# Cross-attention of 16 batches: one instruction order per engine over all units, all low halves of P on GpSimd

## The diff under test

One string per engine (`PE_PROGRAM`, `ACT_PROGRAM`, `DVE_PROGRAM`, `POOL_PROGRAM`) now gives the order of all units of the cross-attention, over all 16 batches, in place of steps and slots; its middle part covers two batches and is repeated six times. All low halves of P are made by GpSimd, except in the last batch, where nine of 13 stay with VectorE. VectorE makes the two halves of the negated maximum with reductions instead of a copy and a subtraction, and `attended` reads the weighed sums from PSUM directly and has two reductions, without ScalarE's copy and VectorE's sum of two SBUF tensors. In the head, the second half of the query (`Q`) comes after the first projection unit, VectorE casts the weights to bf16 in place of ScalarE, the normalised rows have eight places in place of four, and a projection waits for the part of `clow` that it reads. The loops of the rounds behind the attention are written out. The load of the bias column moves to another queue.

```diff
-KV_SLOTS = [[0, 1], [2, 3], [8, 9], [4, 5], [6], [10, 7], [], [11], [12], [13], [], [], [14]]
-M_COUNT = [0, 0, 0, 3, 1, 2, 2, 4, 4, 3, 2, 2, 3]
-M_SLOTS = [list(range(sum(M_COUNT[:k]), sum(M_COUNT[:k + 1]))) for k in range(NCH)]
-
-
-
-PE_ORDER, PE_FIRST = '0mKm1mwWKm', 'K0RmmKm1wKWm'
-DVE_ORDER, DVE_FIRST = 'mpammKmK', 'KmapmKKmm'
-ACT_ORDER, ACT_FIRST = '0K1K', 'KR0K1K'
-LOW_AT = [0, 0, 0, 4]
-SHIFT_SLOT = 10
-SHIFT_POS = [M_SLOTS[SHIFT_SLOT][0], NM - 1]
+KV_ORDER = [0, 1, 2, 3, 4, 5, 6, 8, 9, 7, 10, 11, 12, 13, 14]
+KV_POS = {u: n for n, u in enumerate(KV_ORDER)}
+FIRST_V = next(u for u in KV_ORDER if u >= KUNITS)
+SHIFT_POS = [21, NM - 1]
...
+PE_PROGRAM = [
+    ("KQKKKKKKKmmKmmKmmKmmKmKmmKmKmmmKmmmKmmKmKmmmKmmsKmKmmKmsmsKmsmsKwmsswKmmsswwmwsKmmsswwmKmsmswmwsKmsm"
+     "swKmswmswmKmmswswmmKmmswswmKswsKmwwswKsswKswswKswsKmmwswKmmswswKmswKmmswswm", 1),
+    ("KmmswswmKmmswswmKmswmsKmwsmwKmmswswmKmmswswKmmswsKmwswKmswwKmwwKsswKmmsswwmKmsswwmKsmswKmmsswwmKmmss"
+     "wwmKmsmswmwsKmsmwsKmwsmwKmmswswmKmmswswmKmmswsKwwsKmswwKsswwKsswKmmswswmKmswswmKsmwsKmmwsw", 6),
+    ("KmmswswmKmmswswmKmswmsKmwsmwKmmswswmKmmswswKmmswsKmwswKmswwKmwwKsswKmmsswwmKmsswwmKsmswKmmsswwmKmmss"
+     "wwmKmsmswmwsKmsmwsKmwsmwsmwwwmsmswwmswmwsmswmsmswwmwwsswswssswwsswwsswwsswwswswswwssswwswswwswssswws"
+     "wwwwww", 1),
+]
+ACT_PROGRAM = [
+    ("KQKKqqKqqKqKqqKqKqqKKqqKKKKKKKKKRKeKKRKeeKeeKeeKeeeKeeKeeeKeeKeeKReeKeeKeKReeKeeKeeK", 1),
+    ("eeKeKeeKeKeeKeeKeeKeeKeKeeKReeKeKeeKeKRKeeeeKKeeKeeKeeKeeKeeeKeeKeKeeRKeeKeKeeKReKeeKe", 6),
+    ("eeKeKeeKeKeeKeeKeeKeeKeKeeKReeKeKeeKeKRKeeeeKKeeKeeKeeKeeKeeeKeeKeeeReeeeeeReeeeeeeeeeeeeeeeeeeeeeee"
+     "e", 1),
+]
+DVE_PROGRAM = [
+    ("KQKKKKKKmmKmmKKmmmKmmKmKmmKKmmmmKmmmKmmKKmmmKmmKKmmKmmKmKmmKmmmKmmmKmmmKmmKmmmKmmmKmmKKKKKmmaKmKmmKm"
+     "Km", 1),
+    ("mmKmmmKmmmKmmKmmKmmmKmKmKmmKKKmmaKmmKmKmmKmmmKmmmKmmmKmmKmmKmmKmmmKmKKKKmmaKmmKmKmmK", 6),
+    ("mmKmmmKmmmKmmKmmKmmmKmKmKmmKKKmmaKmmKmKmmKmmmKmmmKmmmKmmKmmmmmmmmapppppppppa", 1),
+]
+POOL_PROGRAM = [
+    ("ccccccccpppppppppppcppppc", 1),
+    ("pcppcppppppppcccppcpppppppppcppcpp", 6),
+    ("pcppcppppppppppppppppppppppppp", 1),
+]
+
+
+def program(parts):
+
+    return "".join(letters * times for letters, times in parts)
...
+GPS_CHUNKS, LAST_GPS = list(range(NCH)), [0, 3, 6, 9]
+GPS_LOW = [(b, k) for b in BATCHES for k in range(NCH) if k in (GPS_CHUNKS if b < B - 1 else LAST_GPS)]
+DVE_LOW = [(b, k) for b in BATCHES for k in range(NCH) if (b, k) not in GPS_LOW]
...
-        negmax = sb("negmax", [P, HP])
-        mparts = sb("mparts", [P, HP, 2], bf16)
-        osb2 = sb("osb", [P, 2, 4 * OW])
-        osb = osb2[:, :, :].rearrange("p a (h c) -> p (a h) c", c=OW)
-        osum = sb("osum", [P, HP, 2 * DH])
-        orec = sb("orec", [P, HP])
+        mcell = sb("mcell", [P, HP, 3])
+        mhalves = mcell[:, :, :].rearrange("p h c -> p (h c)").bitcast(bf16).rearrange("p (h c) -> p h c", c=6)
+        mparts = mhalves[:, :, 3::2]
+        oparts = sb("oparts", [P, 2, 4, 64])
+        orec = sb("orec", [P, 2, 4])
...
-        h0 = prob[1][:, :].rearrange("p (t n) -> p t n", n=D)
+        h0 = [prob[1][:, t * D:(t + 1) * D] for t in range(HALF)]
+        h0 += [plow[t // 2][:, :].bitcast(f32)[:, t % 2 * D:(t % 2 + 1) * D] for t in range(TILES - HALF)]
...
+            contexts = iter([(b, quarter) for b in BATCHES[1:] for quarter in range(4)])
+            chunks = iter(GPS_LOW)
+            for letter in program(POOL_PROGRAM):
+                if letter == "c":
+                    low_context(*next(contexts))
+                if letter == "p":
+                    low_prob(*next(chunks))
...
+            def query(half):
+
+                for t in range(HALF * half, HALF * half + HALF):
+                    pe.wait_ge(h0_rdy, t + 1)
+                    if t >= 2:
+                        pe.wait_ge(h0T_rdy, t - 1)
+                    for k in range(KT):
...
+                pe.wait_ge(clow_done, 4 * b + low_quarters(u))
...
+            projections = iter([(b, u) for b in BATCHES for u in KV_ORDER])
+            fronts = iter([(b, m) for b in BATCHES for m in FRONT])
+            scores = iter([(b, h) for b in BATCHES for h in range(2 * NCH)])
+            weighings = iter([(b, k, half) for b in BATCHES for k in range(NCH) for half in range(2)])
+            for letter in program(PE_PROGRAM):
+                if letter == "Q":
+                    query(1)
+                if letter == "K":
+                    project(*next(projections))
+                if letter == "m":
+                    b, m = next(fronts)
+                    if m < MUNITS:
+                        max_scores(b, m)
+                    else:
+                        shift_rows(b, m - MUNITS)
+                if letter == "s":
+                    score_half(*next(scores))
+                if letter == "w":
+                    weigh(*next(weighings))
...
-            act.wait_ge(ld_w, 32)
-            for n in range(2):
-                nc.scalar.copy(w_hi[n][:, :, :], w_f[n][:, :, :]).then_inc(w_rdy, 1)
...
+            dve.wait_ge(ld_w, 32)
+            for n in range(2):
+                nc.vector.tensor_copy(w_hi[n][:, :, :], w_f[n][:, :, :]).then_inc(w_rdy, 1)
+            for t in range(TILES):
+                if t % HALF == 0:
+                    dve.wait_ge(rs0_rdy, t // HALF + 1)
+                nc.vector.tensor_scalar(h0[t], x_all[:, t * D:(t + 1) * D], mv0[:, t, 0:1], rs0[:, t:t + 1],
+                                        ALU.subtract, ALU.mult).then_inc(h0_rdy, 1)
+            dve.wait_ge(ld_b, 16)
+            link(nc.vector.tensor_scalar_mul(bq4[:, :], bcol[:, 0, :], DH ** -0.5))
+            dve.wait_ge(ld_c, 16)
+            nc.vector.tensor_copy(ident_bf[:, :], ident)
...
+            def shift(b, half):
 
                 hps = slice(4 * half, 4 * half + 4)
-                wait(dve, m_free, step, MUNITS, (half + 1) * (MUNITS // 2))
-                if half == 0:
-                    wait(dve, shift_done, step, 2, 0)
-                nc.vector.tensor_reduce(negmax[:, hps], maxes[:, hps, :], AX.X, ALU.max, negate=True).then_inc(max_done, 1)
-                wait(dve, max_done, step, 4, 2 * half + 1)
-                nc.vector.tensor_copy(mparts[:, hps, 0], negmax[:, hps]).then_inc(max_done, 1)
-                wait(dve, max_done, step, 4, 2 * half + 2)
-                nc.vector.tensor_tensor(mparts[:, hps, 1], negmax[:, hps], mparts[:, hps, 0], ALU.subtract)\
+                dve.wait_ge(m_free, MUNITS * b + (half + 1) * (MUNITS // 2))
+                wait(dve, shift_done, 2 * b + half - 1)
+                nc.vector.tensor_reduce(mcell[:, hps, 0], maxes[:, hps, :], AX.X, ALU.max)
+                nc.vector.tensor_reduce(mhalves[:, hps, 3], maxes[:, hps, :], AX.X, ALU.max, negate=True)\
+                    .then_inc(max_done, 1)
+                dve.wait_ge(max_done, 2 * b + half + 1)
+                nc.vector.tensor_reduce(mcell[:, hps, 2], mcell[:, hps, 0:2], AX.X, ALU.add, negate=True)\
                     .then_inc(shift_ready, 1)
 
-            def attended(step):
-
-                wait(dve, out_copied, step, 1, -1)
-                nc.vector.reciprocal(orec[:, :], osb[:, :, 64])
-                nc.vector.tensor_tensor(osum[:, :, :], osb[:, :, 0:32], osb[:, :, 32:64], ALU.add).then_inc(out_summed, 1)
-                wait(dve, out_summed, step, 1, -1)
-                col = step.half(-1) * D
-                rows = slice(64 * step.par, 64 * step.par + 64)
+            def attended(b):
+
+                dve.wait_ge(pv_done, NCH * (b + 1))
+                rows = ps_out[:, :, 0:4 * OW].rearrange("p a (h c) -> p a h c", c=OW)
+                nc.vector.reciprocal(orec[:, :, :], rows[:, :, :, 64]).then_inc(out_inverse, 1)
+                dve.wait_ge(out_inverse, b + 1)
+                nc.vector.tensor_tensor(oparts[:, :, :, :], rows[:, :, :, 0:64],
+                                        orec[:, :, :].unsqueeze(3).to_broadcast([P, 2, 4, 64]), ALU.mult)\
+                    .then_inc(out_read, 1)
+                dve.wait_ge(out_read, b + 1)
+                col = b // 2 * D
+                parts = oparts[:, :, :, :].rearrange("p a h (q j d) -> p (a h) j d q", q=2, j=2)
                 for j in range(2):
-                    half = slice(64 * j, 64 * j + 64)
-                    dst = att_all[rows, bass.ds(col, D)] if step.i is not None else att_all[rows, col:col + D]
-                    nc.vector.tensor_tensor(dst.rearrange("p (h j d) -> p h j d", h=HP, j=2)[:, :, j, :],
-                                            osum[half, :, j * DH:(j + 1) * DH],
-                                            orec[half, :].unsqueeze(2).to_broadcast([64, HP, DH]), ALU.mult)\
-                        .then_inc(att_done, 1)
-
-            def steps(step):
-                for k in range(NCH):
-                    ms = list(M_SLOTS[k]) if step.front else []
-                    kv = list(KV_SLOTS[k]) if step.front else []
```

(141 more changed lines are left out.)

215 lines of the change are left out of this document (93 added, 122 removed).

## The computation

```python
def _L0_xattn_ref(Q, K, V, Wq, bq, Wk, bk, Wv, bv, Wo, bo):
    B, S, _ = Q.shape
    def proj(x, W, b):
        return (x @ W.T + b).reshape(B, -1, H, D_K).transpose(0, 2, 1, 3)
    q, k, v = proj(Q, Wq, bq), proj(K, Wk, bk), proj(V, Wv, bv)
    scores = jnp.einsum('bhqd,bhkd->bhqk', q, k) / jnp.sqrt(jnp.float32(D_K))
    attn = jax.nn.softmax(scores, axis=-1)
    ctx = jnp.einsum('bhqk,bhkd->bhqd', attn, v)
    return ctx.transpose(0, 2, 1, 3).reshape(B, S, H * D_K) @ Wo.T + bo

x = x + _L0_xattn_ref(_layernorm(x), ctx_1024, ctx_1024, ...)
x = x + _L0_attn_ref(_layernorm(x), ...)
x = x + _L0_ffn_ref(_layernorm(x), ...)
```

## The kernel as it stood

| | us |
|---|---|
| median of three runs (912.35 to 913.10) | 913.04 |
| profiled execution, its own time | 913.35 |
| its span in the profile | 911.6 |
| TensorE busy (matmuls) | 775.6 (85%) |
| VectorE busy | 709.1 (78%) |
| ScalarE busy | 438.4 (48%) |
| GpSimd busy | 461.3 (51%) |

### Its profile

The page is one execution under the profiler, slowest core; times in us unless marked ns, Lnnn a source line. Parts: engine busy times, 40 slices in busy tenths (PEclk is TensorE's granted clock), DMA queues, the critical chain, the costliest instruction groups (busy, mean ns, idle before and its releaser), DMA issues.

```text
span 911.6 us, 21239 instructions
## 1 busy us (share of the span) xinstructions
PE 775.6 (85%) x8600; PEld 532.9 (58%) x8600; DVE 709.1 (78%) x1335; ACT 438.4 (48%) x843; POOL 461.3 (51%) x294
## 2 busy tenths in 40 slices
PE   2779998999899899989998998999887577888887
PEld 1336675667576666667676676667566344445443
DVE  3687887878787777879787887888786688888774
ACT  2325665566556556556555665566556122222220
POOL 2603776566485757566574766566273703030210
PEclk9899999999999999999999999999998677989797
DMA  4774433433433433433442443443241000000000
GB/s 162 240 183 136 135 89 105 110 118 74 136 95 108 125 87 120 95 118 74 136 128 64 136 97 106 100 122 70 64 112 38 0 1 1 13 0 12 0 12 12
DMA packets 37378, 80.52 MB, mean 88 GB/s; under 512 B 7532, under 2 KB 19076, under 8 KB 37284
## 3 DMA queue, kind: packets, MB, share of 16 engines
q1 hardware_dynamic: 29080, 72.79, 29.0%
q10 hardware_dynamic: 7696, 4.35, 1.9%
q0 software_dynamic: 512, 2.11, 0.7%
HBM read 35.49 MB, written 4.19 MB: 44 GB/s over the span
## 4 chain that ended last, share of the span: by engine, by line
PE 53%; DVE 32%; ACT 5%; issue 4%; DMA 3%; SPq 1%; POOL 1%; ACTq 0%; DVEq 0%
PE ps_kv L585 12%; PE ps_kv L576 9%; DVE maxes L1052 9%; PE ps_out L654 7%; PE ps_front L600 7%; PE ps_score L632 6%; DVE mparts L1065 4%; DVE kstack L1108 3%; DVE klow L1035 3%; DMA kstack<-khigh 2%; DVE vstack L1042 2%; DVE kstack L1230 2%; ACT khigh L863 1%; PE ps_front L617 1%; PE ps_score L714 1%
## 5 line engine op out<-in xcount | busy, mean ns | idle before, releaser
L481 POOL TENSOR_TENSOR plow<-prob 128x1024 bf16<-128x1024 f32 (+1 forms) x154 | 290.0, 1895 | 177.6 <-ACT prob L883 137.2
L1052 DVE TENSOR_REDUCE maxes<-ps_front 128x1 f32<-128x512 f32 (+1 forms) x416 | 262.8, 665 | 36.4 <-PE ps_front L600 34.7
L883 ACT ACTIVATE prob<-ps_score 128x512 f32<-128x512 f32 (+1 forms) x416 | 245.1, 598 | 62.6 <-PE ps_score L632 29.5
L632 PE MATMUL ps_score<-qstack,kstack 98*128 98x128 bf16 (+1 forms) x1664 | 161.9, 221 | 10.2 <-ACT prob L883 9.2
L600 PE MATMUL ps_front<-kstack,qstack 96*128 96x512 bf16 (+1 forms) x512 | 151.1, 337 | 19.7 <-DVE maxes L1052 12.3
L443 POOL TENSOR_TENSOR clow<-cbuf 128x801 bf16<-128x801 f32 x64 | 117.9, 1865 | 83.3 <-DMA cbuf<-in_ctxT 81.3
L632 PEld LDWEIGHTS ps_score<-qstack,kstack 98*128 98x128 bf16 (+1 forms) x1664 | 119.8, 99 | 59.1 <-ACT prob L883 11.6
L654 PE MATMUL ps_out<-vstack,prob 128*128 128x65 bf16 (+1 forms) x1664 | 132.3, 195 | 2.5 <-POOL plow L481 1.2
L654 PE MATMUL ps_out<-vstack,plow 128*128 128x65 bf16 (+1 forms) x1664 | 131.5, 193 | 0.0
L585 PE MATMUL ps_kv<-w_hi,cbuf 128*128 128x256 bf16 (+1 forms) x416 | 115.6, 278 | 12.7 <-DVE klow L1035 12.7
L654 PEld LDWEIGHTS ps_out<-vstack,prob 128*128 128x128 bf16 (+1 forms) x1664 | 117.3, 98 | 4.0 <-DVE plow L1022 1.8
(11 more groups left out here) (187 smaller groups left out, 991.0 us busy)
## 6 DMA issues: line engine op xcount, KB each, us to landing
cbuf<-in_ctxT SPq DMA_DIRECT2D x16, 1601.0 KB, 7.1
kstack<-khigh SPq DMA_DIRECT2D x256, 100.1 KB, 2.2
kstack<-klow SPq DMA_DIRECT2D x128, 100.1 KB, 2.2
q_stacked<-kstack ACTq DMA_DIRECT2D x12, 256.0 KB, 4.8
qstack<-q_stacked SPq DMA_DIRECT2D x15, 192.0 KB, 6.9
cbuf<-in_weT SPq DMA_DIRECT2D x2, 1024.0 KB, 6.6
out<-vstack SPq DMA_DIRECT2D x8, 128.0 KB, 1.7
wqkv_sb<-in_wqkv POOLq DMA_DIRECT2D x1, 768.0 KB, 5.2
```

The costliest lines, as they stand in the source:

```text
L481: nc.gpsimd.tensor_tensor(plow[slot][0:n, :], prob[slot][0:n, :], p_high(slot, 0, HP * P)[0:n], ALU.subtract).then_inc(plow_gps, 1)
L632: mm = nc.tensor.matmul(ps_score[0:nn, S_BANK[h], j * P:(j + 1) * P], kstack[par][0:98, hp, n0:n0 + nn], qstack[par][0:98, q_at(hp), :], s ...
L883: nc.scalar.activation(prob[slot][0:nn, e * 512:e * 512 + 512], ps_score[0:nn, S_BANK[h], :], ACT.Exp)\
L1052: nc.vector.reduce_max(maxes[:, hp:hp + len(unit), n], ps[:, 0:len(unit) * nn].rearrange("p (h k) -> p h k", k=nn), AX.X).then_inc(m_free, 1)
```

## Timing with the edit

Run time went down by 6.9%.

The kernel after takes 849.99 us (848.5 to 854.05) where the one before takes 913.07 us on the same chip: a ratio of 0.9313 with a 95% interval of 0.9277 to 0.9348, 63 us less. The execution profiled took 849.75 us; its span is 847.9 us.

A forecast was written before the change was run, and what follows sets the result against it. No engine was full; fixed slots and hand-overs between engines bound the kernel. Period 39 us, head about 6, filling and draining 6 and written-out rounds about 2 summed to 53 us, 913 to 860 us, range 836 to 890.

The forecast's parts named there:

- the casts of the maximum: Between the last maximum and TensorE's shift rows: two contended casts of 1.28 us, most of 2.5 us a batch off VectorE.
- VectorE's three low halves of P: In each batch, three operations of 1.38 us were to leave VectorE, 4.1 us a batch.
- The size of the period's fall: In the 16-batch pipeline: period from 39.2 to 36.6 us, 2.6 less, 39 us over 15 intervals.
- TensorE's own work: In each batch: about 80,000 columns at 0.43 ns, so about 34 us, with 5 us lost to waits.
- 32.4 us a batch: GpSimd's load in each batch after taking the low halves of P, still under TensorE's 34 us.
- The way to the other side: In the pipeline: GpSimd becomes the engine all wait for, period 40.5 us, about 925 us; chance of slower 0.08.
- Head and filling: Before the first projections, about 6 us earlier; filling and draining of the pipeline at the shorter period, another 6.
- writing their loops out: In the rounds behind the attention: written-out loops were to save about 2 us.

## Review

### Why the prediction was right in its total and wrong in two of its terms

**The main cause of the gain** is the period, the mean of the 15 intervals between the ends of two batches: 39.2 us before and 34.5 us after, 70.4 us in all. In the middle, from the third batch to the 13th, a batch went from 40.9 to 36.3 us, and of that TensorE's idle time from 3.7 to 0.9 us. The gain has two parts that need each other. With the old slots and all the new operations the period was 37.5 us and the kernel took 886 us; with the new order and all the old operations it was 41.7 us and 962 us; with both it is 34.5 us and 850 us. So the new operations are worth 1.7 us a batch under the old order and 7.2 under the new one, and the new order is worth 3.0 us a batch with the new operations and costs 2.5 with the old ones. What the order takes away are TensorE's waits for the exponentials, for the low half of K and for the copies of K: 13.6 us of 280 us in the middle with the old slots and all the new operations, and no such wait is seen in the kernel after.

**What the operations do.** The prediction named the casts of the maximum, mean 1.28 us for four elements, and put them on the path; that was right. Their price was the wait for GpSimd: at 310.46 us of the kernel before a cast starts as an operation of GpSimd does and ends 1.84 us later with it; the reductions in its place took 0.16 to 0.17 us, all 96 of them. The small forms alone (reductions for the casts, the weighed sums read from PSUM) brought the old order from 916 to 888 us. Under the new order the cast and the subtraction behind it alone took the time from 850 back to 912 us (the kernel before took 917 us on that chip), for the casts got as long as 3.7 us. Of the 4.3 us a batch that this cost, 3.0 are idle time of TensorE and 1.3 are longer busy time, at a granted clock of 0.96 in place of 0.99. The Trainium skill, "SBUF — State Buffer", section "SBUF: two separate sides", calls the port pair that VectorE and GpSimd share "an exclusive lock, not a bandwidth split", and says that the one that comes second fully blocks. The traces agree for the operation of GpSimd under way: the cast of 1.84 us ended 0.03 us behind it. In a chain of such operations a cast was let in at the first change in some cases (1.51 us) and passed over at two or three changes in others (3.68 and 5.15 us); what decides this stays open. The same page, section "Who interferes with whom", states that a reduction of VectorE on this chip never contends, while a cast can; the 160 to 173 ns of the reductions here agree.

**VectorE's three low halves of P**, 1.38 us each, stood in the sum as 4.1 us a batch taken off VectorE. That relief moves the time only where VectorE or its hand-overs hold TensorE. Moved alone, on top of the small forms and with the old slots, they changed nothing that can be told (888 and 886 us, the intervals overlap). Put back under the new order they cost 1.85 us a batch, 879 us in place of 850 (by the ratios to the kernel before, 25 us).

**The size of the period's fall** was the first term missed. The prediction expected the period to go from 39.2 to 36.6 us, 2.6 us less and 39 us of gain. It fell by 4.7 us, to 34.5, 70 us of gain. The prediction took 39.2 us as the time of each batch, but that is a mean with two short intervals at the end; in the middle a batch took 40.9 us. It took 34 us as TensorE's own work, from 0.43 ns a column, and left 2.6 us above it for waits. In the kernel after TensorE is busy 35.4 us of each batch in the middle, a little more than that floor, and idle for 0.9. So it was the allowance for waits that was too large. That the 36.6 lies near the 36.3 of the middle is luck, as it was taken off the mean. Of the 70.4 us the first 13 intervals brought 61.4 and the last two, the draining, 9.0.

**GpSimd** was forecast at 32.4 us a batch and is at 30.7, for its operations on the context took 1.52 us each, where their means had been 1.88 and 2.02 us. Up to the last batch VectorE had no long operation left that reads two SBUF tensors. The way to the other side, GpSimd as the engine that all wait for, did not come: it waits 43 us for the exponentials in 276 us ahead of its low halves, and TensorE shows no wait for any of them there. The trace of before could have shown the 1.52 as well: the median of these operations was already 1.524 us, and only the mean was higher.

**Head and filling** were the second term missed, with the wrong sign: 12 us of gain was forecast (6 for the head, 6 for the filling and the draining together), and the first batch ended 8.3 us later than before. The first projection did come earlier, at 24.0 in place of 29.2 us. But the load of the second context, 1.6 MB, which stood ahead of the copies that stack K, was now issued between their two halves; a copy behind it landed after 7.2 us, and TensorE took up the next projections of K at 71.0 us. With that load issued ahead of the copies the first batch ended 7.6 us earlier and the kernel took 843 us. The four rounds behind the attention took 1.6 us less, where 2 were forecast for writing their loops out. No run shows that term: two kernels with the old loops and the new small operations spent 204.6 and 205.5 us there, the kernel after 205.8.

The total, 850 us against a forecast of 860, came out near because the two misses are of opposite sign: 31 us more from the period, some 20 us less from the head and the filling. That they nearly cancel is luck.

What stays open: of the 7.2 us a batch that the old operations cost under the new order, the casts with their subtraction alone explain 4.3 and the low halves alone 1.85; the rest, about 1 us, is ScalarE's copy, VectorE's sums from it and what the parts do to each other, and these were not run apart. How much better an order made for the old operations would be wasn't tried either. A place that costs less for the low halves on VectorE may exist as well.

### What to carry to other kernels

When a schedule is packed, look first at the short operations on the path between engines: a factor of ten between the minimum and the maximum of a tiny instruction says that it waits inside, and the engine that it waits for will be busier after the packing. Take such operations off what the two engines share first (here with reductions, and with one operand in PSUM), then pack. Either alone gives here a gain of 30 us or a loss of 46 us, both together 63. And a packed order says nothing of the DMA queues: place a big load where no small transfer that an engine waits for stands behind it. When you take the time of one batch from the first and the last of a pipeline, look at the intervals one by one: the last two, 55 us together before, hid 1.7 us of each batch in the middle.

### What the runs showed of the hardware

- A cast of VectorE of 128x4 elements from SBUF to SBUF waits inside its own duration for GpSimd: 0.17 us alone, 1.84 us behind one operation, 5.15 us behind a part of one and three more. Where operations of GpSimd follow each other at once it can be passed over at two or three changes from one to the next (3.68 and 5.15 us), and in the same kernels others were let in at the first (1.51 us).
- Reductions from SBUF to SBUF of 16 or 8 elements a partition to four did not wait: 160 to 173 ns in all 96 cases, beside a GpSimd that is busy 58.7 of 69 us. Nor did VectorE's subtractions of a PSUM and an SBUF tensor (682 ns for 128x512 in the kernel after, 685 before).
- A subtraction of two SBUF tensors on VectorE and one on GpSimd hold each other up. GpSimd's on the context took 1.51 to 2.58 us before and 1.52 to 1.53 us after; VectorE's on P, 128x1024, took 1.21 to 2.45 us before.
